# Query projection between the two halves of the output projection, in a two-layer cross-attention

## What was changed

On TensorE `project_q(k + 3)` moves from the end of the step to the place after the first half of `project_out` (and of `project_group`) and after `denominators`; the second halves come behind it. On ScalarE the call of `q_hi` moves from the start of the step, where it took pair k+2, to its end, where it takes pair k+3; `q_hi(2)` stands ahead of the loop.

```diff
--- before.py
+++ after.py
@@ -754,12 +754,12 @@
                     project_out(u, (0, 1))
                 if k > 0 and k <= LAST and k % 4 == 0:
                     denominators(k // 4 - 1)
+                if ok(k + AHEAD):
+                    project_q(k + AHEAD)
                 if k < GROUPS:
                     project_group(k, range(4, 8))
                 if 0 <= u < LAST - 1:
                     project_out(u, (2, 3))
-                if ok(k + AHEAD):
-                    project_q(k + AHEAD)
 
 
         @block.scalar
@@ -905,9 +905,8 @@
                     act.wait_ge(out_done, L1 - PAIRS + n - 16 + 1)
                 nc.scalar.copy(slice_parts(n)[0], w_st[:, n % WBUF, :, :]).then_inc(sl_hi, 1)
 
+            q_hi(2)
             for k in STEPS:
-                if ok(k + 2):
-                    q_hi(k + 2)
                 if ok(k):
                     exps(k)
                 if ok(k + 1):
@@ -928,6 +927,8 @@
                     slice_high(SLICE_OF[k])
                 if 1 <= k % PAIRS <= XT and k // PAIRS < TOTAL - 1:
                     high_tile(k // PAIRS + 1, k % PAIRS - 1)
+                if ok(k + AHEAD):
+                    q_hi(k + AHEAD)
 
 
         @block.vector
```

## What the kernel has to compute

```python
# x (2, 2048, 512), ctx (2, 128, 1024), 16 heads of 64
q, k, v = x @ Wq, ctx @ Wk, ctx @ Wv          # inner size 1024
logits = einsum('bhqd,bhkd->bhqk', q, k) * 64 ** -0.5
logits += col_bias                            # -20 * (1 - mask) in the columns of a few tokens
out = einsum('bhqk,bhkd->bhqd', softmax(logits), v)
x = out @ Wo + bo + x                         # residual
```

## Where the time went without the edit

| | before |
|---|---|
| median time of 3 runs | 1064.4 us (1063.1 to 1069.4) |
| profiled execution, its time and its span | 1068.7 us, 1066.9 us |
| TensorE busy | 1040.0 us (97%) |
| VectorE busy | 869.9 us (82%) |
| ScalarE busy | 860.4 us (81%) |
| GpSimd busy | 762.4 us (71%) |
| mean granted clock of TensorE | 0.998 of full speed |

### Profiler output for the unedited kernel

The page is one execution under the profiler, slowest core; times in us unless marked ns, Lnnn a source line. Parts: engine busy times, 40 slices in busy tenths (PEclk is TensorE's granted clock), DMA queues, the critical chain, the costliest instruction groups (busy, mean ns, idle before and its releaser), DMA issues.

```text
span 1066.9 us, 17591 instructions
## 1 busy us (share of the span) xinstructions
PE 1040.0 (97%) x4844; PEld 865.3 (81%) x4844; DVE 869.9 (82%) x1275; ACT 860.4 (81%) x1675; POOL 762.4 (71%) x603
## 2 busy tenths in 40 slices
PE   7999999999999999999999999999999999999988
PEld 7889977888887888888877888888887888888867
DVE  6867877888888888888877788888887888888874
ACT  6567879988888888888888889898887888888871
POOL 2013459987786878788877888887876778687672
PEclk9999999999999999999999999999999999999999
DMA  8966656363556445354666555353547444353543
GB/s 324 298 191 208 202 160 181 93 187 81 167 145 170 147 120 148 103 170 112 183 166 178 170 138 176 110 165 91 175 129 181 133 134 137 108 159 87 146 122 101
DMA packets 101936, 165.37 MB, mean 155 GB/s; under 512 B 34224, under 2 KB 40784, under 8 KB 100688
## 3 DMA queue, kind: packets, MB, share of 16 engines
q1 hardware_dynamic: 101504, 164.22, 53.5%
q10 hardware_dynamic: 336, 0.02, 0.0%
HBM read 103.83 MB, written 26.28 MB: 122 GB/s over the span
## 4 chain that ended last, share of the span: by engine, by line
PE 87%; DMA 3%; SPq 2%; DVE 2%; ACT 2%; issue 1%; POOL 1%; ACTq 0%; POOLq 0%
PE bank L577 30%; PE bank L642 29%; PE bank L626 10%; PE lg_pair L600 5%; PE lg_pair L613 5%; DMA qa<-qa 3%; PE bank L694 2%; PE bank L697 2%; PE lg_pair L642 1%; PE lg_pair L725 1%; DMA res<-Wk 1%; PE bank L725 1%; SPq L484 1%; DVE o_lo L1031 1%; ACT qa L781 1%
## 5 line engine op out<-in xcount | busy, mean ns | idle before, releaser
L1210 POOL TENSOR_TENSOR p_lo<-probs,p_hi 128x512 fp32r<-128x512 f32 x256 | 326.0, 1293 | 179.3 <-ACT p_hi L878 178.5
L781 ACT CAST qa<-bank 64x512 fp32r<-64x512 f32 x256 | 148.8, 581 | 111.1 <-PE bank L577 106.1
L1004 DVE TRANSPOSE_TENSOR_REDUCE mred<-lg_pair 128x32 f32<-128x1024 f32 x128 | 159.9, 1250 | 96.0 <-PE lg_pair L600 96.0
L1185 POOL TENSOR_TENSOR o_f<-o_f,bc 128x512 f32<-128x512 f32 x128 | 166.2, 1299 | 90.0 <-DMA bc<-rows_d 89.1
L642 PE MATMUL bank<-o_hi,wo_hi 128*128 128x512 f32 x488 | 193.3, 396 | 0.0
L642 PE MATMUL bank<-o_lo,wo_hi 128*128 128x512 f32 x488 | 190.5, 390 | 0.0
L642 PE MATMUL bank<-o_hi,wo_lo 128*128 128x512 f32 x488 | 190.4, 390 | 0.0
L1112 DVE TENSOR_TENSOR o_f<-bank,o_f 64x512 f32<-64x512 f32 x256 | 173.7, 679 | 17.6 <-ACT o_f L885 0.8
L997 DVE TENSOR_TENSOR qb<-bank,qa 64x512 fp32r<-64x512 f32 x256 | 171.4, 670 | 8.7 <-ACT qa L781 4.6
L1192 POOL TENSOR_TENSOR o_lo<-o_f,o_hi 128x512 fp32r<-128x512 f32 x124 | 161.9, 1306 | 6.5 <-DMA v_d<-o_lo 3.4
L885 ACT COPY o_f<-bank 64x512 f32<-64x512 f32 x256 | 149.2, 583 | 9.4 <-POOL o_lo L1192 3.2
(11 more groups left out here) (168 smaller groups left out, 1635.1 us busy)
## 6 DMA issues: line engine op xcount, KB each, us to landing
bc<-rows_d SPq DMA_DIRECT2D x128, 256.0 KB
qa<-qa SPq DMA_DIRECT2D x128, 128.0 KB, 2.7
qb<-qa SPq DMA_DIRECT2D x128, 128.0 KB, 2.5
x_f<-x_d SPq DMA_DIRECT2D x36, 256.0 KB, 4.2
x_f<-xT SPq DMA_DIRECT2D x32, 256.0 KB, 4.2
res<-xT SPq DMA_DIRECT2D x32, 256.0 KB, 4.4
x_d<-res SPq DMA_DIRECT2D x32, 256.0 KB, 4.3
res<-x_d SPq DMA_DIRECT2D x28, 256.0 KB, 4.5
```

The costliest lines, as they stand in the source:

```text
L781: nc.scalar.copy(qa[0:D, buf, h, :], q_bank(k)[h * D:(h + 1) * D, :]).then_inc(qhi_done, 1)
L1004: nc.vector.tensor_reduce(mred[:, buf, :], lg_pair[buf][:, :].rearrange("p (b q) -> p b q", q=32), AX_X, ALU.max, apply_transpose=True).th ...
L1185: nc.gpsimd.tensor_tensor(o_f[:, k % OBUF, :], o_f[:, k % OBUF, :], bc[:, k % BBUF, :], ALU.mult).then_inc(on_done, 1)
L1210: nc.gpsimd.tensor_tensor(p_lo[:, h, :], probs[:, h, :], p_hi[:, h, :], ALU.subtract).then_inc(plo_done, 1)
```

## Forecast, written ahead of the run

TensorE, busy 97% of the span, was taken to bound the kernel. 1064 + 73 for middle steps + 3 for the first eight - 5 for earlier copies = 1135 us; predicted 1133 us, range 1100 to 1150.

## Timing with the edit

Run time went up by 3.8%.

The changed kernel takes 1106.5 us (median of 4 runs, 1103.5 to 1111.7), the kernel before in the same comparison 1065.9 us: ratio 1.0375, 95% interval 1.0348 to 1.0403. It is slower by 40 us, in the direction and the range that were forecast, and by little more than half of the forecast loss.

The account below looks back on a forecast made before the run.

Parts of the forecast that it names:

- TensorE has no slack: In middle steps TensorE has no idle time in 7.26 us, so reordering matmuls cannot shorten a step, only make TensorE wait.
- ScalarE's part: The cast ending step k is the one that stood first in step k+1, so ScalarE's order does not change.
- The late addition: VectorE adds the output (0.75 us) before the next block maximum, which starts about 1.2 us into the step, not 0.95.
- the projection's place alone: The query projection's weight load, due 3.18 us into the step, waits about 0.35 us for VectorE's subtraction to free the bank.
- 0.62 us for a step: A middle step grows from 7.26 to 7.88 us: subtraction ends at 3.74, then 0.06, then 4.08 for 18 matmuls.
- 118 equal steps: About 118 middle steps each lose 0.62 us, together 73 us.
- The small terms: The first eight steps lose an estimated 3 us; earlier copies may save about 5 of 8.3 us of logits' waits.

## Looking back

### Why the prediction was right, and where its sizes were off

**The cause.** The changed kernel is 40 us slower because TensorE, in nearly every step of the middle, waits ahead of the query projection for VectorE: about 0.33 us in 79 of the 86 plain steps, those without the denominators' matmul, and about 0.1 us in the 28 with it. The projection writes the only query bank, and VectorE frees that bank with the low-part subtraction of the pair before. That subtraction stands behind the block maximum of the step's logits. At its full length it ended 3.5 to 3.6 us into the step in every run, wherever the projection stood. When the projection came last in the step, 20 matmuls were ahead of it and it started 4.53 us after the first logits matmul, long after the bank was free. With only 14 ahead it would start at 3.17 us and has to wait until 3.50. The number that shows it: with TensorE's order of the change kept to the instruction and this subtraction halved, the kernel took 1068.5 us, 1.0009 of the kernel before (0.9996 to 1.0021), in place of 1.0375.

**TensorE has no slack, so a new order can only lose: right.** Steps were 7.25 us of back-to-back matmuls. With the projection after three of the output's four quarters, where the bank is free in time, the kernel took 1066.9 us, 0.9988 of before, with an interval that holds 1.

**ScalarE's part changes nothing: right.** A cast at the end of one step and at the start of the next is the same place in ScalarE's order.

**The late addition makes the wait longer: right.** The output tile now ends with the step, so VectorE adds it ahead of the next block maximum. With that addition cut to an eighth of its columns the kernel took 1093.7 us, 1.0244 of before. So the addition is about 14 us of the loss and the place of the projection about 26 us. The forecast gave the addition too much: 0.27 us of a step's 0.62, where it measured 0.11 (7.70 against 7.59). For the projection's place alone it had 0.35 us, and 0.34 was measured (7.59 against 7.25). That this agrees so well is partly luck: the projection's first matmul started earlier than forecast and the wait cost more behind it, and the two, told below, nearly cancel there. The late addition is harmless where the projection doesn't wait, as the run with three quarters ahead shows, which had the same late addition.

**0.62 us for a step: too much, it was 0.45.** This is the term that was mis-sized. The forecast let the projection's weight load start 0.06 us after VectorE's subtraction, at 3.74 + 0.06 = 3.80 us into the step, and counted 4.08 us from there to the next step. In one step of the changed kernel's trace:

- VectorE was through with the subtraction 3.63 us after the step's first weight load (626.24 - 622.61), not 3.74: the addition started 0.42 us into the step in place of 0.45 (1.2 less the addition's 0.75), and the block maximum came 0.67 us behind it, less than the 0.75 us that the addition's row lasts.
- With the load at 3.80 us the first matmul would start 0.22 us behind it, as before the change (608.34 and 608.56), at 4.02. In fact it started at 3.72 us, 0.30 us earlier: 0.09 us after the subtraction's end and only 0.03 us after the start of the row of weight loads.
- Behind the wait came an extra cost that the forecast lacked: the projection's first four matmuls take 1.01 us from start to start (626.33 to 627.34), without a wait 0.91 (608.56 to 609.47 before the change). Up to the next step it is 4.20 us in place of 4.08, that is 0.12 more.
- Together: 0.62 - 0.30 + 0.12 = 0.44 us.

**118 equal steps: too many.** One step in four has the denominators' matmul ahead of the projection, which had cost it 0.28 us already (7.53 against 7.25). Those steps went to 7.70 us as well, and so lost 0.17 us. The right sum is 86 x 0.45 + 28 x 0.17 = 43.5 us where 73 stood, and with it the forecast's own sum gives 1064 + 43.5 + 3 - 5 = 1105.5 us.

**The small terms: near in size, the reason for one not shown.** The first steps were put at +3 us and gave +1.3. The forecast wanted 5 us back because the earlier cast starts its copies earlier. The cast does start earlier, 6.95 us into the step in place of 7.68, and the time lost in overlong steps fell from 12.4 to 6.7 us. But with the subtraction halved the cast starts as early (6.95 us), and overlong steps still cost 12.0 us, with 6.0 us of waits for copies; with the projection after three quarters of the output it was 8.9 us, with 4.1 us of waits. With the projection after one quarter, where the steps are longest (8.37 us), no step was overlong. So the saving may as well come from the longer steps, which leave each copy more time. Each figure is of one profiled execution, and the cause stays open. No gain in the kernel's time was seen from it: 1068.5 us with the subtraction halved and 1066.9 us with three quarters ahead, 1067.1 us for the kernel before.

The Trainium skill says on the page "Perfetto Trace Analysis", in "Optimization Strategy", that a gap which recurs for a stretch on the engine that should be full can mean too little SBUF or PSUM. The trace agrees: the pause of about 0.33 us recurs in 79 of the 86 plain steps and is a wait for one bank. In "Matmuls" this page of the Trainium skill advises to rotate independent groups through several banks so that emptying one overlaps filling the next. No run here gave the projection a second bank, so what that would bring wasn't tried.

### What to carry to other kernels

Before moving a producer to an earlier place on a full engine, find when its buffer comes free, and whether that moment hangs on the start of the same step. If it does, moving the producer ahead of that moment doesn't start it earlier but leaves more work behind a fixed moment: here each matmul moved from ahead of it to behind it costs its whole 0.227 us once the slack is used up. A step took 7.25, 7.70 and 8.37 us a step with three, two and one quarters ahead. Look also at what the move puts last in the step, since its consumer may then stand ahead of the work that frees the buffer.

### What the runs showed that was not expected

A pause on TensorE costs about 0.1 us more than the pause itself. From the projection's first matmul to the next logits it takes 630.53 - 626.33 = 4.20 us behind a pause, where 18 matmuls at 7.25 / 32 = 0.2266 us are 4.08; the run with one quarter ahead shows the same on 21 matmuls (8.37 - 3.50 = 4.87 against 4.76). Most of it lies between the projection's first matmul and its second, which follows 0.31 us later in place of 0.23 (medians of the steps without the denominators' matmul). The cause of that is not known.

The idle time of TensorE shows less than half of this loss. The spans differ by 37.9 us. Of that appear 17.1 us of idle time ahead of line 577's matmuls, where there were 2.0, and TensorE's busy time rose from 1040.0 to 1065.9 us with the same 4844 matmuls, because each row of 0.39 us covers 0.16 us of the pause behind it and the first one after it is drawn out. The weight loads' busy time stayed (865.3 and 862.0 us), and their share fell from 81% to 78% of the span. The Trainium skill warns of this in "Perfetto Trace Analysis", "Identifying the Most-Contended Engine": for TensorE it takes the rate of arithmetic and the share of the weight loads as measures and not the share of the matmuls. The trace agrees, as the matmuls' share hardly moved (97% and 96%). The surest reading was the time from one step's first matmul to the next.
